# Second buffer for a one-hot table, masking in the last tile only, and rank loads at another place of VectorE's program

### What does this kernel compute?

```python
# x: [1250, 512] after the graph layer and a layer norm; E=64, K=6, C=234
router_logits = x @ router_w.T + bias
shared_out = silu(x @ shared_gate.T) * (x @ shared_up.T) @ shared_down.T / 2     # 2 shared experts
topk_p, topk_i = top_k(softmax(router_logits), K); topk_p /= sum(topk_p) + 1e-9
flat_e = topk_i.reshape(-1); order = argsort(flat_e)        # stable: token order in an expert
slot = pos - group_starts                                    # rank of the pair in its expert
valid = slot < C                                             # the rest is dropped
expert_in[se, slot] = x[st]                                  # gather of the tokens
expert_out = silu(expert_in @ w_gate.T) * (expert_in @ w_up.T) @ w_down.T
out = x + shared_out + segment_sum(gate * expert_out, token)
```

### What was edited?

It does five things. `hot_hi` gets a second buffer, placed over `h1` (a buffer of the earlier graph stage), and `table_high(w)` waits for the table of tile w - 2. `choose` reads the index from `i6_all` directly and computes the masked copy `i6` in the last tile only, and `place` compares with the capacity alone except in the last tile. `lo` is no longer raised by one: ScalarE's input is an iota that starts at 0 (`iota0_h`, made by GpSimd at the start), and `s_pl` is signalled by the instruction that writes `lo`. VectorE's loads of ranks (`first_loads`) move from behind the loop over tiles into its slot s = 2 NT + 4, which is two slots before the product `hidden(NT - 1)`, behind `tokens_listed` of the slot before.

```diff
+        iota0_h = sb("iota0_h", [P, P], F16)
...
+        hot_hi = [hot_hi, h1.bitcast(F16)[:, 0:TOPK * P].rearrange("p (k m) -> p k m", k=TOPK)]
...
+            g.iota(iota0_h[:, :], [[1, P]], base=0, channel_multiplier=0,
+                   allow_small_or_imprecise_dtypes=True).then_inc(s_cst, 1)
             g.memset(zrows[:, :], 0.0).then_inc(s_z, 1)
...
-                    m = T.matmul(ps[:, 5, 0:P], hot_lo[:, k, :], hot_hi[:, k, :], start=False, stop=False,
+                    m = T.matmul(ps[:, 5, 0:P], hot_lo[:, k, :], hot_hi[w % 2][:, k, :], start=False, stop=False,
...
+                else:
+                    act.wait_ge(s_cst, 14)
                 for k in range(TOPK):
-                    m = A.activation(dist6[:, k, :], iota_h[:, 0:P], ACT.Abs, scale=-1.0, bias=lo[:, w, k:k + 1])
+                    m = A.activation(dist6[:, k, :], iota0_h[:, :], ACT.Abs, scale=-1.0, bias=lo[:, w, k:k + 1])
...
+            def expert_of(w):
+                return i6_all[:, w, :] if w < NT - 1 else i6[:, :]
+
             def choose(w):
-                ok, okm = valid[:, bass.ds(w, 1)], vm1[:, bass.ds(w, 1)]
-
-                own.mark(V.tensor_scalar(i6[:, :], flat(i6_all[:, bass.ds(w, 1), :]), ok, okm, ALU.mult, ALU.add))
-                own.wait()
+                if w == NT - 1:
+                    own.mark(V.tensor_scalar(i6[:, :], i6_all[:, w, :], valid[:, w:w + 1], vm1[:, w:w + 1], ALU.mult, ALU.add))
+                    own.wait()
                 own.mark(V.tensor_tensor(hot_e[:, :, :], iota_e[:, :].rearrange("p (a e) -> p a e", a=1).broadcast_to([P, TOPK, E]),
-                                         i6[:, :].rearrange("p (k a) -> p k a", a=1).broadcast_to([P, TOPK, E]), ALU.is_equal))
+                                         expert_of(w).rearrange("p (k a) -> p k a", a=1).broadcast_to([P, TOPK, E]), ALU.is_equal))
...
             def place(w):
-                ok = valid[:, bass.ds(w, 1)]
...
-                own.mark(V.tensor_scalar(keep[:, :], slot[:, :], float(CAP), ok, ALU.is_lt, ALU.mult))
+                if w < NT - 1:
+                    own.mark(V.tensor_single_scalar(keep[:, :], slot[:, :], float(CAP), ALU.is_lt))
+                else:
+                    own.mark(V.tensor_scalar(keep[:, :], slot[:, :], float(CAP), valid[:, w:w + 1], ALU.is_lt, ALU.mult))
...
-                own.mark(V.scalar_tensor_tensor(out=lo[:, w, :], in0=half[:, :], scalar=float(-P), in1=slot[:, :],
-                                                op0=ALU.mult, op1=ALU.add))
-                own.mark(V.scalar_tensor_tensor(out=hi[:, :], in0=i6[:, :], scalar=2.0, in1=half[:, :],
+                V.scalar_tensor_tensor(out=lo[:, w, :], in0=half[:, :], scalar=float(-P), in1=slot[:, :],
+                                       op0=ALU.mult, op1=ALU.add).then_inc(s_pl, 1)
+                own.mark(V.scalar_tensor_tensor(out=hi[:, :], in0=expert_of(w), scalar=2.0, in1=half[:, :],
                                                 op0=ALU.mult, op1=ALU.add))
...
-                V.tensor_scalar(lo[:, w, :], lo[:, w, :], 1.0, None, ALU.add).then_inc(s_pl, 1)
 
             def table_high(w):
-                if w:
-                    dve.wait_ge(s_tab, w)
+                if w >= 2:
+                    dve.wait_ge(s_tab, w - 1)
                 for k in range(TOPK):
-                    m = V.tensor_scalar(hot_hi[:, k, :], iota_h[:, 0:P], hi[:, k:k + 1], None, ALU.is_equal)
+                    m = V.tensor_scalar(hot_hi[w % 2][:, k, :], iota_h[:, 0:P], hi[:, k:k + 1], None, ALU.is_equal)
...
+            ranks = Ranks(dve, rank, 1, U + 1)
             hidden(0)
...
                     if s == 2 * NT + 3:
                         tokens_listed()
-            ranks = Ranks(dve, rank, 1, U + 1)
-            ranks.first_loads(*range(1, U + 2))
+                    if s == 2 * NT + 4:
+                        ranks.first_loads(*range(1, U + 2))
```

### What does the profiler show before the change?

One profiled execution on the slowest core, in us unless ns is written; L12 is line 12 of the kernel. 1 busy time (PEld: TensorE's weight loads), 2 busy tenths in 40 slices (PEclk: granted clock), 3 DMA queues, 4 the chain that ended last, 5 costly groups with the idle time before them and its releaser, 6 DMA issues.

```text
span 823.8 us, 15395 instructions
## 1 busy us (share of the span) xinstructions
PE 744.3 (90%) x3719; PEld 593.2 (72%) x3720; DVE 626.6 (76%) x1333; ACT 551.0 (67%) x978; POOL 299.3 (36%) x206
## 2 busy tenths in 40 slices
PE   3699999988989999799999999999999999999960
PEld 2477777777777667687778888887888878888750
DVE  7989997688887886568887776779766796777820
ACT  7888873555434566568786766778676786767830
POOL 1000000000000000338666655757755666756530
PEclk9599999999999999999999999999999999999995
DMA  8000009211136001479999998999998998899636
GB/s 288 1 0 1 2 12 224 73 66 63 52 105 279 27 26 45 144 196 312 339 326 313 302 319 217 254 314 338 325 276 213 285 345 267 266 321 270 180 39 128
DMA packets 56290, 155.50 MB, mean 189 GB/s; under 512 B 12943, under 2 KB 13071, under 8 KB 55408
## 3 DMA queue, kind: packets, MB, share of 16 engines
q1 hardware_dynamic: 34224, 117.94, 39.0%
q0 software_dynamic: 22016, 37.00, 22.0%
HBM read 141.39 MB, written 35.10 MB: 214 GB/s over the span
## 4 chain that ended last, share of the span: by engine, by line
PE 52%; issue 20%; DVE 16%; DMA 4%; ACT 3%; DVEq 2%; POOL 1%; ACTq 1%; POOLq 0%
PE ps L789 38%; PE ps L609 8%; DVE w_lo L1599 4%; DMA xs<-beta 4%; PE ps L782 3%; PE ps L802 1%; DVE st L1374 1%; DVEq L100 1%; ACT w_hi L1066 1%; PE ps L657 1%; DVE xs L1401 1%; DVE zone L1398 1%; DVE zone L1394 1%; PE ps L597 1%; DVE mask L1473 1%
## 5 line engine op out<-in xcount | busy, mean ns | idle before, releaser
L1599 DVE TENSOR_TENSOR w_lo<-wbufs,w_hi 128x1024 fp32r<-128x1024 f32 x192 | 229.1, 1221 | 8.6 <-issue 3.0
L482 POOL DMA_INDIRECT xn<-t_rows,tokidx x91 | 130.5, 1434 | 260.2 <-DVE tokidx L1541 206.1
L1066 ACT ACTIVATE w_hi<-wbufs 128x1024 fp32r<-128x1024 f32 x192 | 190.4, 1075 | 2.8 <-PE ps L609 1.7
L789 PE MATMUL ps<-w_hi,xt_hi 128*128 128x512 f32 x364 | 148.4, 408 | 11.0 <-DVE w_lo L1599 10.3
L789 PE MATMUL ps<-w_hi,xt_lo 128*128 128x512 f32 x364 | 142.2, 391 | 0.0
L789 PE MATMUL ps<-w_lo,xt_hi 128*128 128x512 f32 x364 | 142.1, 390 | 0.0
L486 POOL DMA_INDIRECT out<-t_t,tokidx x49 | 89.6, 1829 | 69.7 <-ACT t_t L1087 45.3
L1087 ACT ACTIVATE t_t<-ps,kept 128x512 f32<-128x512 f32 x91 | 62.7, 689 | 64.6 <-PE ps L789 64.0
L1605 DVE TENSOR_TENSOR xt_lo<-ps,xt_hi 128x512 fp32r<-128x512 f32 x91 | 62.0, 688 | 54.6 <-ACT xt_hi L1071 54.5
L486 POOL DMA_INDIRECT odd_sums<-t_t,tokidx x42 | 72.2, 1718 | 58.7 <-issue 41.0
L789 PEld LDWEIGHTS ps<-w_hi,xt_hi 128*128 128x128 f32 x364 | 68.3, 188 | 29.8 <-DVE w_lo L1599 13.5
(11 more groups left out here) (230 smaller groups left out, 1353.6 us busy)
## 6 DMA issues: line engine op xcount, KB each, us to landing
wbufs<-expert_w SPq DMA_DIRECT2D x64, 1536.0 KB, 10.1
xs<-beta POOLq DMA_DIRECT2D x1, 2560.0 KB, 29.0
t_rows<-zone SPq DMA_DIRECT2D x10, 256.0 KB, 2.0
out<-xs SPq DMA_DIRECT2D x10, 256.0 KB, 2.3
odd_sums<-xs SPq DMA_DIRECT2D x10, 256.0 KB, 2.0
out<-odd_sums POOLq DMA_DIRECT2D x1, 2560.0 KB, 15.2
xs<-x SPq DMA_DIRECT2D x1, 2304.0 KB
zone<-shared_gu SPq DMA_DIRECT2D x1, 2048.0 KB, 12.5
```

What stands on the lines that cost most here:

```text
L482: g.indirect_dma_start(gx[h][e % U], None, t_dram, listed(e, h), bounds_check=N - 1, oob_is_err=False).then_inc(done, 16)
L789: m = T.matmul(ps[:, bank, :], a[i][:, c, :], b[j][:, column + c * D:column + (c + 1) * D], start=(c == 0 and p == 0), stop=(c == chunks - ...
L1066: A.activation(w_hi[s % 2][:, cols], wbuf[s][:, cols], ACT.Copy).then_inc(e_wh, 1)
L1599: V.tensor_tensor(w_lo[s % 2][:, cols], wbuf[s][:, cols], w_hi[s % 2][:, cols].bitcast(F32), ALU.subtract).then_inc(e_wd if part == 2 else ...
```

### How long did it take before?

| | |
|---|---|
| time, median of 3 runs | 828.0 us (827.37 to 831.85) |
| the profiled execution: time, span | 825.51 us, 823.8 us |
| mean granted TensorE clock | 0.972 |
| busy, TensorE / VectorE / ScalarE / GpSimd | 744.3 / 626.6 / 551.0 / 299.3 us |
| 240 to 316 us (tiles 1 to 8 of the shared experts): TensorE, VectorE, ScalarE busy | 68.96, 63.18, 43.51 of 76 us |
| 316 to 333 us | 16.81, 8.01, 8.30 of 17 us |
| 333 to 345 us (last tile, first expert) | 9.09, 6.49, 5.78 of 12 us |
| 345 to 790 us (expert loop) | 432.29, 343.98, 335.11 of 445 us, DMA share 0.90 |

### What did the forecast say?

TensorE was taken to run the shared-expert stage nearly without a break, with only 8.9 us of waits for VectorE, and what hangs on them, to win: 4.2 + 1.1 + 2.2 = 7.5, less 0.2, so 828.0 - 7.3 = 820.7 us, range 817.5 to 825.0.

### Faster or slower?

Faster: a run takes 1.3% less time than it did.

| | before | after |
|---|---|---|
| time, median of 6 runs each | 827.68 us (826.17 to 831.85) | 815.92 us (815.3 to 819.74) |
| ratio, 95% interval | | 0.9869 (0.9849 to 0.989) |
| profiled execution: time, span | 825.51, 823.8 us | 815.3, 813.6 us |
| granted TensorE clock | 0.972 | 0.973 |

The changed kernel is faster by 11.8 us in the medians (827.68 - 815.92), by 10.8 us going by the ratio (9.1 to 12.5) and by 10.2 us in the two profiles (823.8 - 813.6). The ratio here and those of the experiments are estimates over the repeated runs, each with its 95% interval; they need not be the quotient of the two medians. The forecast was 820.7 us, 817.5 to 825.0, which is 7.3 us less than before: right way, too small. Two executions in the experiments, of 1261 and 4193 us, were in a slow state and are left out of every median and ratio.

A forecast was written before the change was run, and what follows sets the result against it.

The forecast's parts named there:

- The mask waits: Shared-expert stage: the five repeated TensorE waits for `mask` go, the first loses only 0.28 us; 4.2 of 5.0 us fall.
- The short waits for `hsh_lo`: Shared-expert stage: three short TensorE waits, behind the same VectorE work as `mask`, fall too, 1.1 us.
- The end of the stage: End of shared-expert stage: with rank loads done earlier, the last `hsh_lo` comes at 336.40 instead of 338.56, 2.2 us earlier.
- the way to the slower side: Expert loop: earlier weight loads, base stores and gathers collide on DMA engines 90% busy, giving 830 us; chance of slower 0.04.
- the 0.2 us taken off for waits that move: Expert loop behind the stage: the shift should reach the end, less 0.2 us, making 7.5 us into 7.3.
- 4.2 + 1.1: Shared-expert tiles: saving from `mask` waits, 4.2 us, plus that from the three short `hsh_lo` waits, 1.1 us.
- what hangs on them later: Behind the shared-expert stage's 8.9 us of TensorE waits: later effects that could also be won, given no size.

### Why the prediction had the right way and too small a gain

**The cause of the gain is that TensorE's waits for VectorE's `mask` and `hsh_lo` fell from 8.9 to 1.7 us, at two places: through the second buffer, with the dropped masking, in the shared-expert tiles, and through the earlier loads of ranks at their end.** In the traces the buffer is the larger part: alone it took 5.46 us out of the stretch from the first prefix sum to the token count, where the move of the loads took 2.1 us out of the stretch behind it. In time the two can't be ranked: the buffer alone made the kernel 5.9 us faster (ratio 0.9928, 0.9906 to 0.9949), the moved loads alone 4.9 (0.9941, 0.9918 to 0.9964), and the changed kernel lost 5.6 of its 10.8 us by the ratio without the buffer and 5.3 without the move. The dropped masking alone gave 2.1 us (0.6 to 3.7). What the buffer does is plain from the traces: VectorE used to stand 7.7 us in nine waits for TensorE to free the high one-hot, and the time came out again as TensorE's waits for `mask` and `hsh_lo`, which VectorE writes next.

**The mask waits: right.** The prediction said that five of six mask waits go and the first keeps all but 0.3 us. Measured: 5.0 us became 0.7 in a single wait. It took this from VectorE's stand of 0.85 us before the high one-hot and the 0.28 us of the dropped index instruction; the traces show that the stand counts most. With the buffer alone 3.9 us of repeated mask waits became 0.4; with the masking change alone 2.5 us of them stayed. Only both together clear them.

**The short waits for `hsh_lo`: right.** 1.1 us in three waits were to go and went.

**The end of the stage: right in the trace.** The last `hsh_lo` was to come 2.2 us earlier; from the token count to the last down projection the profile lost 2.09 us, 2.1 with this move alone, and 2.1 came back when it was undone. The expert loop behind it did not take it back: from the first transposition of expert 0's hidden rows to TensorE's last matmul it was 449.8 us before and 450.4 after. So the way to the slower side, that the earlier loop would lose the gain to the DMA engines, did not happen; the 0.2 us taken off for waits that move were 0.66 us in the profiles, from the last down projection to the end.

**The step that failed is the term "4.2 + 1.1" for the shared-expert tiles, which was too small.** It took a wait of TensorE to cost its own length: besides the 8.9 us of waits it named "what hangs on them later", and put nothing in the sum for it. From the first prefix sum to the token count the trace lost 7.79 us, of which 5.0 were the waits of that stretch. Each of the eight waits had also cost about 0.15 us by a slower start of the work behind it (0.20 us in the chain for a prefix behind a wait and 0.04 without one; 3.05 us for 12 matmuls and 2.81), 1.23 us together; the step from one buffer to two in the otherwise changed kernel gives 0.27 us for each of six waits. And 1.56 us came from TensorE's clock: in the profiled execution of before, eight matmuls behind the first mask wait ran at 1.2 GHz (36 matmuls took 10.00 us against 8.44). That row, a granted clock of 0.55 at 246 to 249 us, was there to be read in the trace of before. These two make 2.8 of the 2.9 us by which the profiles' 10.2 us exceed the forecast 7.3; 0.65 us more ahead of the stage and 0.66 us less behind it cancel.

**Is the clock's share a gain of this change?** At most in part, and not through the length of that wait alone. Before this wait TensorE had four short groups of work and two waits in 4.5 us. Eight kernels were profiled once each. The clock fell there in two of the three whose first mask wait was still 1.07 us (the kernel before and the one with the buffer alone; not the one with the rank loads moved alone), in none of the four with 0.74 us, and not in the changed kernel with this wait put back to 1.06 us. Another fall came behind the last `hsh_lo` wait in two of the four profiles where that is 2.8 us, and in none of the four where it is 1.0; and one came behind each of the two waits of 2.6 and 2.8 us for `hh`, at the start of the expert loop, in profiles whose store of the last base rows was slow. The Trainium skill (TensorE: Matmul & The Clock Gate, "What's actually happening") says that the monitor's window runs freely and that the same kernel therefore shows different counts of slow matmuls at its start from run to run. These profiles agree as far as they go, being of different kernels; of one and the same kernel, the changed one, the mean granted clock of six runs was 0.972 to 0.981. It fits that fewer and shorter waits give fewer chances for a fall of about 1.6 us, but how often one comes can't be told from one profile of each kernel.

**What stays open.** The medians differ by 11.8 us, the profiles by 10.2; the profiled execution of before, 825.51 us, was faster than the median of the six timed runs, 827.68. The first 0.65 us of the profiles' difference were there at 240 us, ahead of the stage that was changed. 0.33 of them were there by 144 us; in between the clock fell in both, at 146.3 us in the kernel before (ten matmuls took 4.12 us against 2.58) and at 156.1 us in the changed kernel. Over all eight profiles the first prefix sum started between 243.7 and 245.6 us, and from the last down projection to the end they took 484.5 to 489.6 us, so a difference of 2 us between two single profiles means little unless it is followed to its waits. And the move of the rank loads was worth 4.9 us when done alone (3.0 to 6.8) and 5.3 us when undone, where the traces show 2.1. Clock falls behind the longer wait, and a store of the last base rows that took 4.37 us in one profile and 2.00 in another, move single executions by 1.6 and 2.4 us, but that they make up the rest was not shown.

### What carries over to other kernels?

Where two engines feed each other in turns, look for the helper's stand on the busy engine: one buffer more turned a stand of about 0.85 us per tile into none, and most of the busy engine's own waits went with it. Price a wait of TensorE above its length: here 0.15 to 0.27 us more each, and 1.6 us where the clock falls behind it. Read the granted clock in windows of a few microseconds around the waits before pricing them. Work that needs nothing from its place, such as register loads, belongs in a slot where its engine idles anyway, not between the last product and what TensorE waits for.

### What did the hardware show that was not expected?

TensorE's clock fell to 1.2 GHz, at 245.3 us, though TensorE was never idle for longer than 1.1 us at a time: it had run short transpositions, small projections and one prefix for 4.5 us. The same sequence kept 2.4 GHz in another execution with the same waits. It fell even without any wait: in six of the eight profiles, between 145.9 and 148.5 us, during or behind 20 matmuls of a single column each that run back to back, and in the other two, the changed kernel's and that with the buffer alone, it didn't. First the kernel before, then the changed kernel:

```profile
144.06 2.29 PE L680 MATMUL ps<-ones_f,zone 128*128 128x1 f32 x20
146.21 4.12 PE L657 MATMUL ps<-z_hi,c_upper 128*128 128x512 f32 x10
```

```profile
145.88 2.58 PE L661 MATMUL ps<-z_hi,c_upper 128*128 128x512 f32 x10
```

So a granted clock below full is looked for not only where an engine waits. And a store of 256 KB from the same place took 2.0 us to land in one kernel and 4.4 us in another that differs by one instruction, 90 us earlier; what made it slower is not known.
